# Linear layer of a six-phase kernel: value products of two heads and scores of four heads per group, states by column halves, other order of slots

## What was changed

1. `sums(p, par, g)` does heads 2g and 2g+1 in one group: for each m the two heads' matmuls follow each other, on two row tiles and two column tiles. There are four groups of 16 matmuls per pair in place of eight of 8; L.av counts to 4. AB gets four buffers for two.
2. `scores(p, par, u)` does the scores of four heads in one group, on two row tiles (banks 2 and 3) and two column tiles. Two groups of 16 matmuls in place of four of 8; L.s counts to 2. The second (heads 4 to 7) is in slot 4.
3. `state(x)` does columns 0 to 63 and 64 to 127 of KTM apart, each against the 136 columns of its own four heads. DVE evacuates each half by itself (two instructions of 64 partitions x 136 for one of 128 x 272); the other halves of STM stay zero from a memset on POOL at the start.
4. PE's slots are in another order: `yt` ahead of the last `sums`; `cb0`, `cb1`, `scores` and `nst` ahead of `sums` and `decays`; `kt` and `v` ahead of `k`; the states of slot 7 ahead of the next pair's `scores(0)` and `decays(0)`. 
5. ACT writes Y0 in slot 6, a pair earlier, ahead of HN; it was in slot 0. YT0 is copied ahead of `grow(1)`. POOL makes YR0, now in two buffers, in slot 4, after QP; it was in slot 6.

```diff
-                def sums(p, par, h):
-                    pe.wait_ge(L.a, p * 8 + (h + 1))
+                def sums(p, par, g):
+                    pe.wait_ge(L.a, p * 8 + (2 * g + 2))
...
                     for m in range(TP):
-                        for c in range(2):
-                            k = slice(CK * c, CK * c + CK)
-                            last = pe.matmul(bank[4 + c][r:r + 32, m * P:(m + 1) * P], VG[par][k, m, h, :],
-                                             AB[h % 2][k, m * P:(m + 1) * P], start=True, stop=True)
+                        for h in (2 * g, 2 * g + 1):
+                            r = 32 * (h % 4)
+                            for c in range(2):
+                                k = slice(CK * c, CK * c + CK)
+                                last = pe.matmul(bank[4 + c][r:r + 32, m * P:(m + 1) * P], VG[par][k, m, h, :],
+                                                 AB[h % 4][k, m * P:(m + 1) * P], start=True, stop=True)
...
-                def scores(p, par, g):
-                    if later(p * 8 + (2 * g - 2)):
-                        pe.wait_ge(L.a, p * 8 + (2 * g - 2))
-                    r = slice(32 * g, 32 * g + 32)
+                def scores(p, par, u):
+                    if later(p * 8 + 4 * u):
+                        pe.wait_ge(L.a, p * 8 + 4 * u)
                     for m in range(TP):
-                        for c in range(2):
-                            o = bank[2 + g % 2][CK * c:CK * c + CK, m * P:(m + 1) * P]
+                        for g in range(2):
+                            r = slice(64 * u + 32 * g, 64 * u + 32 * g + 32)
+                            for c in range(2):
+                                o = bank[2 + g][CK * c:CK * c + CK, m * P:(m + 1) * P]
...
+                        for hh in range(2):
+                            c = slice(CK * hh, CK * hh + CK)
+                            o = bank[6 + x % 2][c, 0:ST // 2].rearrange("p (j e) -> p j e", j=J0)
...
+                                last = pe.matmul(o, KTM[:, at + CK * hh:at + CK * hh + CK],
+                                                 values((VW2, VW3)[k - 1][:, b, :]), start=True, stop=(k == 1))
...
                     dve.wait_ge(L.de, n * 8 + (i + 1))
-                    dve.wait_ge(L.s, n * 4 + (i // 2 + 1))
-                    if later(n * 8 + (i - 1)):
-                        dve.wait_ge(L.av, n * 8 + (i - 1))
+                    dve.wait_ge(L.s, n * 2 + (i // 4 + 1))
+                    if later(n * 4 + (i // 2 - 1)):
+                        dve.wait_ge(L.av, n * 4 + (i // 2 - 1))
```

More of the change, by code:

```diff
@@ L178, in program @@
             Y0 = [sb(f"Y0_{i}", [P, TP, P], scope=early) for i in range(2)]
-            YR0 = sb("YR0", [P, TP, P], scope=early)
+            YR0 = [sb(f"YR0_{i}", [P, TP, P], scope=early) for i in range(2)]
             YT0 = sb("YT0", [P, N], scope=early)
@@ new lines, in state @@
+                        if k == 2:
+                            for hh in range(2):
+                                at = (2 * b + 1) * P + CK * hh
+                                o = bank[6 + x % 2][CK * hh:CK * hh + CK, 0:ST // 2].rearrange("p (j e) -> p j e", j=J0)
+                                vw = VW1[0:CK, b, 1, :].rearrange("p (j q e) -> p j q e", j=J0, q=2)[:, :, hh, :]
+                                last = pe.matmul(o, KTM[0:CK, at:at + CK], vw, start=False, stop=True)
+                        last.then_inc(L.full[6 + x % 2], 1)
@@ new lines, in project_out, with project @@
+                    def project_out():
+                        room(7, "wo")
+                        pe.wait_ge(L.free[6], uses(6, n, on, "yo") + 1)
+                        for t in range(TP):
+                            last = pe.matmul(bank[7][:, t * P:(t + 1) * P], YOT[:, t * P:(t + 1) * P],
+                                             wt("out0"), start=True, stop=True)
+                        last.then_inc(L.full[7], 1)
+                    def project(k):
+                        room(1, "qk"[k])
+                        pe.matmul(bank[1][:, :], wt(("q0", "k0")[k]), YT0[:, :], start=True,
+                                  stop=True).then_inc(L.full[1], 1)
@@ L1258, in step @@
                             turn(1, "yt", lambda t: Y0[other][:, t, :])
+                        if post and i == 0:
+                            sums(n - 1, other, 3)
                         if pre and i == 1:
-                            room(1, "mg")
-                            for t in range(TP):
-                                last = pe.matmul(bank[1][:, 40 * t:40 * t + 40], YT0[:, t * P:(t + 1) * P],
-                                                 W[:, vm0 + P:vm0 + 168], start=True, stop=True)
-                            last.then_inc(L.full[1], 1)
+                            project_gates()
+                        if main and i in (2, 3):
+                            spread_logs(i - 2)
+                        if main and i == 4:
+                            scores(n, par, 1)
+                        if pre and i == 6:
+                            turn_logs()
+                        if main and i in (2, 4, 6):
+                            sums(n, par, i // 2 - 1)
+                        if main and i < 7:
+                            decays(n, par, i + 1)
                         if post and i in (1, 2):
@@ L1775, in step @@
                                 dve.wait_ge(L.hn, n - 1)
[L1776 removed]
+                            dve.tensor_tensor(HR[:, :, :], tiles(7), YR0[other][:, :, :], ALU.add).then_inc(L.free[7], 1)
                             dve.wait_ge(L.free[7], uses(7, n, on, "wo") + 1)
```

197 lines of the change are left out of this document (98 added, 99 removed).

## The program it belongs to

```python
def step(carry, inp):                      # one token; 8 heads (h), 2 decays (j), d = e = 16
    S, z = carry
    q_t, k_t, v_t, beta_t, mix_t, g_t = inp
    beta_eff = jnp.minimum(jax.nn.sigmoid(beta_t) * r, 0.9999)
    S = S * beta_eff[..., None, None] + g_t[:, :, None, None, None] * outer(k_t, v_t)
    z = z * beta_eff[..., None] + g_t[:, :, None, None] * k_t[:, :, None, :]
    num = jnp.einsum('bhd,bhjde->bhje', q_t, S)
    denom = jnp.einsum('bhd,bhjd->bhj', q_t, z) + EPS
    y_t = jnp.sum(num / denom[..., None] * softmax(mix_t)[..., None], axis=2)
# out = y @ Wout.T + bout; then a layer norm of x + out
```

## Baseline

| | |
|---|---|
| median of 3 runs | 1742.03 us (1741.76 to 1742.54) |
| profiled execution | 1741.31 us, its span 1739.5 us |
| PE busy in the span | 1233.4 us (71%), mean granted clock 0.846 |
| DVE, ACT, POOL busy | 983.3, 774.6, 683.8 us |
| the eight pairs' slots of the linear layer | from 86.5 us (first `sums` of pair 0) to 436.4 us (first `turn_sums` after pair 7) |
| from the first `sums` of pair 1 to that of pair 7 | 126.0 to 404.0 us: 278.0 us for six pairs, 46.3 us each |

### Profiler output for the unedited kernel

One profiled execution on the slowest core, in us unless ns is written; L12 is line 12 of the kernel. 1 busy time (PEld: TensorE's weight loads), 2 busy tenths in 40 slices (PEclk: granted clock), 3 DMA queues, 4 the chain that ended last, 5 costly groups with the idle time before them and its releaser, 6 DMA issues.

```text
span 1739.5 us, 29682 instructions
## 1 busy us (share of the span) xinstructions
PE 1233.4 (71%) x10496; PEld 812.9 (47%) x10496; DVE 983.3 (57%) x3088; ACT 774.6 (45%) x1753; POOL 683.8 (39%) x662
## 2 busy tenths in 40 slices
PE   3688888888534678887888545755477977878853
PEld 2466666666411235445555443433133645555543
DVE  6434444444736666777773337882666677776331
ACT  0344444343111556666666321322255666666632
POOL 3323332234532224544444546762212455444452
PEclk9999998899755878889998877886587999899867
DMA  7000000000012223433422220002222343332233
GB/s 224 0 2 1 1 1 1 2 1 1 1 63 78 81 66 123 131 113 107 131 74 76 82 73 1 0 0 70 77 75 72 123 125 120 116 121 72 75 96 103
DMA packets 116331, 116.61 MB, mean 67 GB/s; under 512 B 9288, under 2 KB 100040, under 8 KB 116040
## 3 DMA queue, kind: packets, MB, share of 16 engines
q1 hardware_dynamic: 105184, 77.99, 14.5%
q0 software_dynamic: 11008, 36.81, 6.4%
HBM read 73.01 MB, written 42.15 MB: 66 GB/s over the span
## 4 chain that ended last, share of the span: by engine, by line
PE 41%; DVE 18%; issue 15%; ACT 10%; POOL 9%; DMA 4%; SPq 2%; POOLq 0%; ACTq 0%; DVEq 0%
DVE NM L1936 6%; PE bank L1383 5%; PE bank L1346 4%; PE bank L1412 4%; PE bank L1157 3%; PE bank L1360 3%; PE bank L1399 3%; ACT HB L998 2%; PE bank L1214 2%; POOL rs L680 2%; POOL scr_x L771 1%; PE bank L1274 1%; PE bank L1421 1%; PE bank L1185 1%; DMA XD<-scr_x 1%
## 5 line engine op out<-in xcount | busy, mean ns | idle before, releaser
L1936 DVE TENSOR_REDUCE NM<-bank 128x2 f32<-128x512 f32 x512 | 345.9, 686 | 249.9 <-PE bank L1412 246.9
L1022 ACT ACTIVATE PBS<-bank 128x512 f32<-128x512 f32 x512 | 287.4, 599 | 292.0 <-PE bank L1399 291.8
L680 POOL TENSOR_TENSOR rs<-ve,half 128x4 f32<-128x4 f32 x88 | 90.2, 1025 | 512.6 <-DVE ve L1844 334.8
L1412 PE MATMUL bank<-KS,QS 48*128 48x256 bf16 x1024 | 117.5, 314 | 130.7 <-DVE NM L1936 103.8
L1383 PE MATMUL bank<-PBS,V 128*32 128x256 f32 x2048 | 160.0, 437 | 2.4 <-ACT PBS L1022 2.4
L1399 PE MATMUL bank<-QS,KS 50*128 50x256 bf16 x1024 | 110.1, 297 | 58.5 <-ACT PBS L1022 27.8
L1412 PEld LDWEIGHTS bank<-KS,QS 48*128 48x128 bf16 x1024 | 43.5, 102 | 183.1 <-DVE NM L1936 151.0
L895 ACT ACTIVATE DB<-bank 128x512 f32<-128x512 f32 x64 | 38.2, 597 | 154.9 <-PE bank L1171 151.2
L771 POOL DMA_INDIRECT scr_x<-XS,POS x64 | 63.6, 994 | 103.2 <-DVE POS L1903 84.2
L1399 PEld LDWEIGHTS bank<-QS,KS 50*128 50x128 bf16 x1024 | 30.4, 96 | 151.8 <-issue 91.9
L1346 PE MATMUL bank<-XT,W 128*128 128x128 f32 x512 | 78.2, 300 | 25.9 <-ACT HB L998 25.6
(11 more groups left out here) (302 smaller groups left out, 2813.6 us busy)
## 6 DMA issues: line engine op xcount, KB each, us to landing
QS<-scr_q SPq DMA_DIRECT2D x64, 192.0 KB
KS<-scr_k SPq DMA_DIRECT2D x64, 192.0 KB
XD<-scr_x SPq DMA_DIRECT2D x16, 448.0 KB, 4.0
scr_q<-PQ SPq DMA_DIRECT2D x32, 192.0 KB, 2.2
scr_k<-PQ SPq DMA_DIRECT2D x32, 192.0 KB, 2.2
scr_q<-PQ SPq DMA_DIRECT2D x32, 128.0 KB, 2.1
scr_k<-PQ SPq DMA_DIRECT2D x32, 128.0 KB, 2.1
scr_y<-YB SPq DMA_DIRECT2D x16, 256.0 KB, 2.3
```

The source lines that it names most:

```text
L680: pool.tensor_tensor(rs_[:, :], ve_[:, :], half[:, 0:ve_.shape[1]], ALU.pow).then_inc(rstd_sem, 1)
L1022: act.activation(PB[i % PB_SLOTS][:, :, :], bank[1 + i % 2][:, :].rearrange("p (k t) -> p k t", k=2), ACT.Exp).then_inc(A.e, 1)
L1412: last = pe.matmul(bank[3 + a][:, u * T:(u + 1) * T], QS[par][r, b, g + u, qt * P:(qt + 1) * P], KS[par][r, b, g + u, :], start=True, stop ...
L1936: dve.tensor_reduce(NM[:, 2 * b + qt, h:h + 3:2], bank[3 + i % 2][:, :].rearrange("p (u t) -> p u t", u=2), AX_X, ALU.max, negate=True).th ...
```

## Expected

PE was taken as the bound, though not by itself. Six middle pairs from 46.3 to 38.5 us save 47, pairs 0 and 7 together 12: 59 off 1742 gives 1683 us, range 1665 to 1712.

## Timing with the edit

The kernel now needs 2.6% less time.

| | before | changed |
|---|---|---|
| median | 1742.28 us (1741.76 to 1742.62, 4 runs) | 1699.09 us (1696.43 to 1703.15, 4 runs) |
| profiled execution, span | 1741.31, 1739.5 us | 1699.49, 1697.7 us |
| PE busy in the span, mean granted clock | 1233.4 us, 0.846 | 1185.5 us, 0.81 |

The changed kernel is faster: the ratio is 0.9737 with a 95% interval of 0.9711 to 0.9762. That is 43 us less, inside the range of the forecast (1665 to 1712) and 16 us above its number (1683). The two mean clocks can't be compared as they stand: the profile of the kernel before has no record of the clock ahead of 89 us and counts that part as full clock, though the `sums` at 86.51 us take 1.92 us there, what they take at half clock.

What follows compares the result with a forecast made beforehand.

Steps and rivals of the forecast that it cites:

- Work on PE: Per pair on PE: `sums` save 4.0 us, `scores` 2.0, states 2.0, together 8.0 us less work.
- upper bound of 1.87: Two-head `sums` group, if only two tiles work at once: 16 steps, 1.87 us, against 1.00 for four at once.
- Only two tiles at once: Rival, chance 0.10: `sums` and `scores` save nothing but drains, 5.2 us per pair, giving 1725 us.
- The chain: Middle pair walked through PE's waits: q to k 6.3, k to `wo` 8.2, `wo` to next q 21.6, sum 36.0 us.
- The base at full clock: Pair from 172.0 in the kernel before, at 2.4 GHz throughout: 45.0 less 1.2, taken as 43.8 us.
- The clock: Middle pairs: about as many us at half clock as now, 6.9, adding 2.5 us for 38.5 us per pair.
- Pair 0: First pair of the linear layer: 8.0 us less work, less other work to fill waits, so 6 us saved.
- Pair 7: Last pair of the linear layer: 8.0 us less work, less other work to fill waits, so 6 us saved.
- Evacuation takes the place of PE: Rival, chance 0.15: exponentials land behind other evacuations in four of eight slots, a pair loses 2.8 us, 1705 us.
- Half clock for most of each pair: Rival, chance 0.04, the slower one: over 20 us of each pair at 1.2 GHz; throughout PE's work, 1764 us.
- Shorter waits: Rival, chance 0.05: waits such as `turn_sums` and STM are shorter than walked, 1.6 us per pair more, 1670 us.
- The rest costs nothing: Y0 in slot 6, YR0 behind QP on POOL and the memset of STM fit into idle time at no cost.

Runs made afterwards that it cites:

- e1: Changed kernel, but in each group of `sums` the second head's matmuls follow the first's instead of alternating: 1707.61 us, ratio 0.9792 to before.
- e2: Changed kernel, but in each group of `scores` the second pair of heads follows the first instead of alternating: 1707.32 us, ratio 0.9798 to before.
- e8: Kernel before, with eight matmuls nobody reads added in PE's wait ahead of k: 1730.22 us, ratio 0.9916 to before.
- e3: Changed kernel with the states of before, whole 272-column matmuls and one evacuation each: 1694.79 us, ratio 0.9717 to before.
- e4: Changed kernel with heads in sequence in `sums` and `scores` and whole states, only the new slot order kept: 1721.20 us, ratio 0.9883 to before.
- e5: Changed kernel with unread matmuls added in PE's waits, three ahead of `cb1`, five of k, six of `wo`: 1688.61 us, ratio 0.9674 to before.
- e7: Changed kernel with Y0 on ACT moved back from slot 6 to slot 0: 1729.37 us, ratio 0.9917 to before.
- e9: Kernel before with only the moves of Y0 (to slot 6) and YR0 from the change: 1741.71 us, ratio 0.9988 to before.
- e6: Changed kernel with the QX copies on ACT placed behind YOT: 1690.08 us, ratio 0.9674 to before.
- e10: Changed kernel with YOT ahead of QX, `decays(6)` ahead of `yo`, unread matmuls in waits including those before states: 1664.79 us, ratio 0.9550 to before.
- e11: As e10, but with whole states and no unread matmuls ahead of them: 1671.03 us, ratio 0.9589 to before.

## Afterwards

### Why the prediction was right, and where it was off

**Work on PE.** All three terms held. `sums` of two heads 1.01 us (1.00), `scores` of four 1.03 (1.02), the first state 0.37 (0.42); four groups and two groups fewer and the states give the 8.0 us per pair. e1 and e2 show that it is the order of the tiles that does it, and that most of it, not all, is on the chain. The rule of the Trainium skill, "TensorE: Matmul & The Clock Gate", Part 3, that row and column tiles compose, agrees with these rows (four of them here). My upper bound of 1.87 was no bound that the hardware knows: the same matmuls in the worst order cost 1.47. "Only two tiles at once" fell; its nearest likeness, e1 and e2 together, would be 8.5 + 8.2 us over the changed kernel, 1716 for the 1725 I gave.

**The chain.** Pair 1 of the changed kernel against my three stretches: q to k 138.43 - 132.17 = 6.26 us (6.27); k to `wo` 8.32 (8.2); `wo` to the next q, at 169.59, 22.84, of which 3.4 us at half clock cost 1.2, so 21.6 (21.6). The waits came where I put them: `cb1` for re 1.18 (1.4), k for CB 1.70 (1.6), `yo` 0.59 (0.7), `wo` 1.90 (2.1), the third state 0.64 (0.7), the fifth 0.19 (0.55), the first `turn_sums` 0.41 (0.4). DVE's two halves take 0.61 us for the 0.58 I had. `sums` waits for OT no more. The whole list of waits adds up to 41 us, 6.9 per pair, for the 7.4 I had. The full clock figure is 36.4 us from all pairs (36.8 without the first) and 36.2 from the stretches of this one, for 36.0; what the last 0.2 to 0.8 are, the rows do not tell.

**The base at full clock.** I took 43.8 us for the kernel before and wrote that the first half clock stretch costs less than its half, 1.2 us for 3.4. e8 shows 43.3: it costs 1.7, and the rule of 0.5 per us from the earlier trace rows was right for that kernel. This did not enter the forecast, which adds up the new pair from the walk.

**The clock: the term that was mis-sized.** I expected as many us at half clock per pair as before, 6.9, at a cost of 2.5 us. The changed kernel had 55.4 / 6 = 9.2, at 0.35 each: 3.2 us. That is 4 us over six pairs. The reason I gave was that the piece that led to half clock was 2.26 us long and the new ones at most 2.1. In the rows above a wait of 1.90, with small gaps around it, was enough, once the work that stood around it had become shorter. The step that failed is "about as many us as now". My reading is that less work between the same waits is less cover for the clock too. e3 (34.1 us at half clock) and e4 (27.3), with more work in the same order, fit it, and so do e5 and e8, with work added in the waits; e1 (47.8) and e2 (54.6) show little or nothing of it, and each figure is of one execution.

**Pair 0.** The 5.8 us before the first `turn_sums` meet the forecast's 6, but by luck in part: the forecast took 8.0 us of work less 2 us of waits and no loss to the clock, and the changed kernel was at half clock for some 14 us more than before in this part. e5 gets 6.5 us of it back. In the same way the 1699 us that the prediction names for 13 us of half clock in each pair were measured with 9.2; pair 7 made up the rest.

**Pair 7.** This is the largest miss. I took 6 us off for 8.0 us less work; it got 2.3 longer. About 27 us at full clock (e1's pair 7, and 26.9 worked out) against the 23.9 forecast leave 3 us for waits, and 15.1 us at half clock, where before had none, are 5.3; both are estimates. The rows:

```profile
372.77 0.66 PE L1203 MATMUL bank<-W,kT 128*128 128x128 f32 x4 [1.46 <-DVE PR L1684]
...
381.27 1.13 PE L1279 MATMUL bank<-W,YOT 128*128 128x128 f32 x8 [1.50 <-ACT YOT L956]
...
385.89 0.45 PE L1251 MATMUL bank<-VW,KTM 128*64 128x136 f32 x4 [1.18 <-DVE STM L1833]
...
387.77 1.36 PE L1251 MATMUL bank<-VW,KTM 128*64 128x136 f32 x8 [0.79 <-DVE STM L1833]
```

Pair 7 has no preparation of a next pair, so nothing stands between one wait and the next. I had said "less other work to fill waits" and then priced it by a guess, 2 us, where a walk like that of the middle pair was possible.

The account of the 59 - 41.8 = 17.2 us: middle pairs 7 (2.4 from the chain, 4 from the clock, 1 from the cut, 278.0 for 277.0), pair 7 8.3, the other layers 1.7, pair 0 0.2.

**Evacuation takes the place of PE** fell: `decays` waits for DB once in the six pairs, for 0.7 us. The rule of the Trainium skill, "TensorEngine Tiling (Array Packing)", PSUM Bottleneck, is not what bounds this kernel; single evacuations in a chain (CB, YOT, STM) are, not their sum, 20 us of ACT in 37. **Half clock for most of each pair** fell for this kernel, with 9 us of 37 to 41; e7 came half the way to it, 17.1 of 44.0 us, with waits of up to 2.7 us for YOT and 2.2 for Y0. **Shorter waits** fell.

**Y0.** "The rest costs nothing" held, and e7 and e9 add why it is there: it is the condition for the early `yt`, and worth nothing without it.

Still open: why executions of one kernel differ by 7 to 21 us. The traces of e6 and e7 show the same pattern of half clock in nearly each pair (13.7 us, 17.1 us), so a shift of the whole pattern is possible; no run here tests it. Nor was it tried to shorten the wait for CB itself, the train of ACT of 5.04 us.

### What to carry to other kernels

Small matmuls on free row and column tiles are worth issuing in turn; here the price of a group was then the steps of one tile, and the serial order still hid half. When work is taken from an engine that also waits, walk the chain to find the new waits, and then read the granted clock behind each: on PE a wait of 1.9 us was followed by 3.4 us at half clock, some 1.2 us more in the work behind it. If time does not follow the work removed, fill the waits with matmuls nobody reads; it is a cheap test of that cause, and sometimes the cure (12 us before, 10.5 us after, and with two reorderings 34 us).

### What the runs showed of the hardware that I had not expected

- Adding matmuls to the busiest engine made both kernels faster: 8 per pair in the kernel before (ratio 0.9916 [0.9884, 0.9948]), 14 per pair in the changed one (1688.6 for 1699.1 us).
- A us at half clock costs 0.45 us in the kernel before and 0.35 in the changed one, presumably because part of it falls into waits. The Trainium skill, "TensorE: Matmul & The Clock Gate", Part 1 (HAM oscillation), works out the loss as half of the throttled time; these rows are below that.
- Two groups of matmuls on different column tiles, issued one behind the other, overlap: 1.47 us for two groups of 1.00 each. Half of what the issue in turn gives here (1.01 us) comes without any change in the order inside the groups.
- An edit that saves PE 0.5 us per pair at full clock (the halves of states, e10 against e11) brought the changed kernel nothing: without it the median was 4 us lower and the six pairs had 21 us less at half clock (e3).
